# Input gates of an attention LSTM computed two steps at a time and spread over partitions by way of DRAM

**Trace summary.** One profiled execution on the slowest core, in us unless ns is written; L12 is line 12 of the kernel. 1 busy time (PEld: TensorE's weight loads), 2 busy tenths in 40 slices (PEclk: granted clock), 3 DMA queues, 4 the chain that ended last, 5 costly groups with the idle time before them and its releaser, 6 DMA issues.

```text
span 1204.4 us, 76185 instructions
## 1 busy us (share of the span) xinstructions
PE 1137.7 (94%) x34490; PEld 789.5 (66%) x34490; DVE 684.7 (57%) x3223; ACT 474.0 (39%) x1677; POOL 239.7 (20%) x584
## 2 busy tenths in 40 slices
PE   4999999999999999999999999999999999979998
PEld 2667677676677667767677667667767767644443
DVE  4455555555455555555555555555545555439998
ACT  1333333333333333333333333333333333329887
POOL 1011111111111111111111111111111111018997
PEclk9999999999999999999999999999999999979999
DMA  5000000000000000000000000000000000001222
GB/s 225 5 14 13 13 12 13 13 14 11 13 14 13 11 13 13 13 12 13 13 14 13 11 14 13 10 14 13 14 11 13 13 13 11 8 22 45 71 77 73
DMA packets 25459, 28.15 MB, mean 23 GB/s; under 512 B 3248, under 2 KB 20016, under 8 KB 24624
## 3 DMA queue, kind: packets, MB, share of 16 engines
q1 hardware_dynamic: 24416, 21.84, 5.6%
q10 hardware_dynamic: 720, 1.44, 0.3%
HBM read 19.08 MB, written 4.19 MB: 19 GB/s over the span
## 4 chain that ended last, share of the span: by engine, by line
PE 85%; DVE 6%; ACT 4%; issue 3%; DMA 1%; POOL 0%; SPq 0%; POOLq 0%; DVEq 0%
PE bank L753 23%; PE bank L778 19%; PE bank L879 9%; PE bank L733 9%; PE bank L771 8%; PE bank L722 5%; PE bank L725 4%; ACT tg L409 4%; DVE masked L528 3%; DVE aw L541 2%; PE bank L793 1%; PE bank L786 1%; PE bank L742 1%; DMA xa<-in_x_tbd 1%; PE bank L761 1%
## 5 line engine op out<-in xcount | busy, mean ns | idle before, releaser
L778 PE MATMUL bank<-vals,aw 128*2 128x128 f32 (+3 forms) x8192 | 298.7, 273 | 1.4 <-issue 1.4
L753 PE MATMUL bank<-keys,hT 128*8 128x154 f32 (+3 forms) x8192 | 292.0, 294 | 0.0
L753 PEld LDWEIGHTS bank<-keys,hT 128*8 128x8 f32 (+3 forms) x8192 | 202.0, 88 | 60.3 <-DVE hT L548 0.2
L778 PEld LDWEIGHTS bank<-vals,aw 128*8 128x8 f32 (+3 forms) x8192 | 203.2, 88 | 5.8 <-issue 3.6
L404 ACT ACTIVATE expo<-masked,neg_max 128x154 f32<-128x154 f32 x256 | 108.6, 424 | 202.3 <-DVE neg_max L528 202.3
L418 ACT ACTIVATE ctx_attn<-bank,bo 128x32 f32<-128x32 f32 x256 | 73.5, 287 | 279.7 <-PE bank L786 272.1
L557 DVE TENSOR_SCALAR vs<-bank,rden 128x128 f32<-128x128 f32 x256 | 89.9, 351 | 112.0 <-PE bank L778 95.8
L541 DVE TENSOR_TENSOR aw<-bank,cst 128x64 f32<-128x64 f32 x256 | 57.5, 225 | 134.4 <-PE bank L764 134.2
L528 DVE CUSTOM_DVE_ANT_0 masked<-bank,cst 128x154 f32<-128x154 f32 x256 | 81.6, 319 | 75.9 <-PE bank L753 69.8
L326 POOL TENSOR_SCALAR ve<-mv 128x1 f32<-128x1 f32 x64 | 14.2, 221 | 517.6 <-DVE mv L471 517.6
L733 PE MATMUL bank<-wg,ctx_attn 128*32 128x128 f32 x2032 | 112.4, 284 | 4.3 <-issue 1.5
(11 more groups left out here) (101 smaller groups left out, 1629.6 us busy)
## 6 DMA issues: line engine op xcount, KB each, us to landing
ctx_attn<-in_ctx_dup SPq DMA_DIRECT2D x4, 1024.0 KB, 12.6
xb<-in_x_tbd SPq DMA_DIRECT2D x64, 64.0 KB, 1.8
xo<-in_x_tbd SPq DMA_DIRECT2D x16, 256.0 KB, 2.7
out<-res SPq DMA_DIRECT2D x16, 256.0 KB, 2.0
xa<-in_x_tbd SPq DMA_DIRECT2D x63, 64.0 KB, 1.8
wf<-in_w_gates ACTq DMA_DIRECT2D x1, 832.0 KB, 12.0
ew<-in_expert_w SPq DMA_DIRECT2D x1, 512.0 KB, 15.2
bi<-in_b_ih ACTq DMA_DIRECT2D x1, 256.0 KB, 3.6
```

The costliest lines, as they stand in the source:

```text
L753: last = mm(ps_row[g][rows_of(j, width), :], pair_of(hT[g], j * NP + i, i), keys[:, g * J * NP + j * NP + i, :], start=(i == NP - 1), stop ...
L778: last = mm(ps_val[g][rows_of(j, width), :], pair_of(aw[g], j * NP + i, i), vals[:, g * J * NP + j * NP + i, :], start=False, stop=(i == 0 ...
```

**Starting point.**

| what | value |
|---|---|
| time, median of 3 | 1194.89 us |
| profiled execution: its own time | 1206.15 us |
| profiled execution: span | 1204.4 us |
| PE busy | 1137.7 us, 94% |
| PEld (weight loads) busy | 789.5 us, 66% |
| DVE busy | 684.7 us, 57% |
| ACT busy | 474.0 us, 39% |
| PE share of the chain that ended last | 85% |
| "issue" share of that chain | 3% |
| granted TensorE clock, mean | 0.992 |

**Computes.**

```python
def attend(h):
    q = h @ Wq.T
    scores = jnp.einsum('bc,bsc->bs', q, context)
    alpha = jax.nn.softmax(scores, axis=-1)
    ctx = jnp.einsum('bs,bsc->bc', alpha, context)
    return jnp.tanh(jnp.concatenate([ctx, h], axis=-1) @ Wout.T + b_out)

def step(carry, x_t):
    h, c, attn = carry
    inp = jnp.concatenate([x_t, attn], axis=-1)
    gates = inp @ W_ih.T + b_ih + h @ W_hh.T + b_hh
    i, f, g, o = jnp.split(gates, 4, axis=-1)
    c = jax.nn.sigmoid(f) * c + jax.nn.sigmoid(i) * jnp.tanh(g)
    h = jax.nn.sigmoid(o) * jnp.tanh(c)
    out = attn_out = attend(h)
    return ((h, c, attn_out), out)

x = x + scan(step, layernorm(x))          # 128 steps
y = layernorm(x)
gates = softmax(top2(mean_t(y) @ gate_w.T + gate_b))
x = x + sum_e gates[e] * gelu(y @ expert_w[e].T + expert_b[e])
```

**Patch.** The x term and the bias for two steps and both groups are now one product with 128 rows (two steps by 64 sequences) and 512 gate columns, in two halves of 256 columns, in every even step and two pairs of steps ahead. ScalarE copies it to SBUF, one transfer writes it to DRAM, and four read it back so that each quarter of the gate columns lands on its 32 partitions. In every step ScalarE copies each group's 128 by 128 block into its gate bank, behind that group's `c_tanh`; the terms of h and attention are added to what stands there. The attention's PSUM region moves from the gate banks to the banks of the scores, the product of h with the output weights becomes `h_out`, for group 0 behind the first of its value products, and the layer norm pieces move to other steps.

```diff
+        ps_atT = [bank[2 + g][:, 384:384 + NB] for g in range(G)]
+        ps_xg = bank[7][:, :]
...
+            def spread(n):                                    # SyncE
+                sp.wait_ge(s_xe, n + 1)
+                if n >= 2:
+                    for g in range(G):
+                        sp.wait_ge(s_in[g], 2 * n - 2)
+                sp.dma_start(x_dram[n % 2, :, :], x_rows[:, :]).then_inc(s_xd[n % 2], 16)
+                sp.wait_ge(s_xd[n % 2], 16 * (n // 2 + 1))
+                for q in range(J):
+                    sp.dma_start(x_gates[n % 2][32 * q:32 * q + 32, :, :],
+                                 x_dram[n % 2, :, 128 * q:128 * q + 128].rearrange("(u b) h -> b u h", b=NB))\
+                        .then_inc(s_xg[n % 2], 16)
...
+            def place_x_gates(t, g):                          # ScalarE
+                if t % U == 0:
+                    act.wait_ge(s_xg[t // U % 2], SPREAD * (t // U // 2 + 1))
+                if t >= 1:
+                    act.wait_ge(s_tg, 2 * t - 1 + g)
+                act.copy(ps_gates[g], x_gates[t // U % 2][:, t % U * G + g, :]).then_inc(s_in[g], 1)
...
             for t in range(T):                                # ScalarE
+                n = t // 2
                 gates_tanh(2 * t, 0)
                 if t >= 1:
                     attn(2 * t - 1, t - 1, 1)
                 c_tanh(2 * t, 0)
+                if t + 1 < T:
+                    place_x_gates(t + 1, 0)
                 gates_tanh(2 * t + 1, 1)
                 c_tanh(2 * t + 1, 1)
-                if t % 2 == 0 and t // 2 + 1 < STEPS2:
-                    copy_xT(t // 2 + 1)
-                if t % 2 == 1 and t >= 5:
-                    store_z(t // 2 - 2)
+                if t + 1 < T:
+                    place_x_gates(t + 1, 1)
+                if t % 2 == 1 and n >= 2:
+                    store_z(n - 2)
                 exps(2 * t, 0)
                 exps(2 * t + 1, 1)
+                if t % 2 == 0 and n + 2 < STEPS2:
+                    copy_x_rows(n + 2)
+                if t % 2 == 1 and n + 3 < STEPS2:
+                    copy_xT(n + 3)
                 attn(2 * t, t, 0)
...
+            def x_gate_rows(n, half):                         # TensorE
+                if half == 0:
+                    pe.wait_ge(s_xc, n + 1)
+                    if n >= 1:
+                        pe.wait_ge(s_xe, n)
+                to, part = ps_xg[:, 256 * half:256 * half + 256], slice(2 * half, 2 * half + 2)
+                mm(to, ones[:, :], b3[:, part, :, :].rearrange("p q m h -> p (q m h)"), start=True, stop=False,
+                   skip_group_check=True)
+                last = mm(to, xT[n % 2][:, :], wg[:, 0, part, :, :].rearrange("p q m h -> p (q m h)"),
+                          start=False, stop=True, skip_group_check=True)
+                if half == 1:
+                    last.then_inc(s_xp, 1)
...
             for t in range(T):                                # TensorE
+                n = t // 2
                 ka, kb = 2 * t, 2 * t + 1
                 if t >= 1:
                     attn_gates(ka, t, 0)
-                    h_uses(1, False)
+                    h_gates(t, 1)
+                    h_out(1)
                     transpose_attn(kb - 2, 1)
-                if t + 1 < T:
-                    pe.wait_ge(s_tg, ka + 1)
-                    x_gates(t + 1, 0)
+                if t % 2 == 1 and n + 3 < STEPS2:
+                    transpose_x(n + 3)
+                if t % 2 == 1 and n >= 2:
+                    transpose_z(n - 2)
+                if t % 2 == 0 and n + 2 < STEPS2:
+                    x_gate_rows(n + 2, 0)
                 if t >= 1:
                     attn_gates(kb, t, 1)
-                if t % 2 == 0 and t // 2 + 1 < STEPS2:
-                    transpose_x(t // 2 + 1)
-                if t % 2 == 0 and t >= 2:
-                    transpose_y(t // 2 - 1, t // 2 - 2)
-                if t % 2 == 1 and t >= 5:
-                    transpose_z(t // 2 - 2, t // 2)
-                if t + 1 < T:
-                    pe.wait_ge(s_tg, kb + 1)
-                    x_gates(t + 1, 1)
+                if t % 2 == 1 and n >= 1:
+                    transpose_y(n - 1)
+                if t % 2 == 0 and n + 2 < STEPS2:
+                    x_gate_rows(n + 2, 1)
                 scores(ka, 0)
                 scores(kb, 1)
                 transpose_exp(ka, 0)
-                h_uses(0, t == T - 1)
+                if t + 1 < T:
+                    h_gates(t + 1, 0)
                 tail_values(ka, 0)
-                values(0, (3, 2))
+                values(0, (3,))
+                h_out(0)
+                values(0, (2,))
                 transpose_exp(kb, 1)
```

More of the change, by code:

```diff
@@ L38 @@
 FV = FG - 1
+SPREAD = 16 * J
 C_ID = 0
@@ L48 @@
 C_ONE = C_BIG + PC
-C_ALL = C_ONE + NB
+C_ALL = C_ONE + 128
 SLOT = (1, 2, 3, 0)
@@ L77, in constants @@
             c[32 * j + 1 - half:32 * j + R:2, C_BIG + col] = BIG
-    c[[0, 32, 64], C_ONE:C_ONE + NB] = 1
+    c[[0, 32, 64], C_ONE:C_ONE + 128] = 1
     return c
@@ L122, in xattn_moe @@
         b3 = sb("b3", [128, J, 4, 32], BF16)
-        ones = sb("ones", [128, NB], BF16)
+        ones = sb("ones", [128, 128], BF16)
         onesf = sb("onesf", [B, 128], F32)
@@ L159, in xattn_moe @@
         xT = [sb(f"xT{n}", [128, U * B], F32) for n in range(2)]
+        x_rows = sb("x_rows", [128, J * 128], F32)
+        x_gates = [sb(f"x_gates{n}", [128, U * G, 128], F32) for n in range(2)]
+        x_dram = nc.dram_tensor("x_gate_rows", (2, 128, J * 128), F32, kind="Internal").ap()
         y = sb("y", [128, D], F32)
@@ L185, in xattn_moe @@
         ps_gates = [bank[g][:, 0:128] for g in range(G)]
-        ps_atT = [bank[g][:, 128:128 + NB] for g in range(G)]
+        ps_atT = [bank[2 + g][:, 384:384 + NB] for g in range(G)]
         ps_row = [bank[2 + g][:, 0:PC] for g in range(G)]
@@ L190, in xattn_moe @@
         ps_xT = bank[6][:, 0:128]
-        ps_y = bank[7][:, 0:128]
-        ps_zT = bank[7][:, 128:256]
+        ps_zT = bank[4][:, 128:256]
+        ps_y = bank[5][:, 128:256]
+        ps_xg = bank[7][:, :]
         s_kw = sem("kv_weights_loaded")
@@ L232, in xattn_moe @@
         s_xc = sem("ln1_copied")
+        s_xp = sem("x_gates_summed")
+        s_xe = sem("x_gates_copied")
+        s_xd = [sem(f"x_gates_in_dram{n}") for n in range(2)]
+        s_xg = [sem(f"x_gates_spread{n}") for n in range(2)]
+        s_in = [sem(f"x_gates_placed{g}") for g in range(G)]
+        s_go = sem("gate_banks_opened")
         s_xb = sem("xb_loaded")
@@ L288, in load_xa @@
                 sp.dma_start(xa[:, :], x_tb[n * 128:(n + 1) * 128, :]).then_inc(s_xa, 16)
+            def spread(n):
[9 more added lines that the diff above has]
+                        .then_inc(s_xg[n % 2], 16)
             load_xa(1)
             load_xa(2)
+            spread(0)
+            load_xa(3)
+            spread(1)
             for n in range(STEPS2):
+                if n + 4 < STEPS2:
+                    load_xa(n + 4)
+                if n + 2 < STEPS2:
+                    spread(n + 2)
                 if n >= 1:
@@ L295, in _ @@
                     sp.dma_start(xb[:, :], x_tb[n * 128:(n + 1) * 128, :]).then_inc(s_xb, 16)
-                if n + 3 < STEPS2:
-                    load_xa(n + 3)
             def load_x(tile):
@@ L334, in rstd2, with add_z @@
                 pool.tensor_tensor(rs2[:, :], ve2[:, :], mhalf[:, :], ALU.pow).then_inc(s_ys, 1)
+            def add_z(n):
                 pool.wait_ge(s_z, n + 1)
@@ L341, in _ @@
                 pack_tails(g)
-            rstd1(1)
-            rstd1(2)
+            for n in range(1, 4):
+                rstd1(n)
             for n in range(STEPS2):
-                if n + 3 < STEPS2:
-                    rstd1(n + 3)
-                rstd2(n)
+                if n >= 2:
+                    add_z(n - 2)
+                if n + 4 < STEPS2:
+                    rstd1(n + 4)
+                if n >= 1:
+                    rstd2(n - 1)
+            add_z(STEPS2 - 2)
+            rstd2(STEPS2 - 1)
+            add_z(STEPS2 - 1)
             pool.wait_ge(s_gv, 5)
@@ L386, in store_z, with copy_x_rows @@
                          ps_zT.rearrange("p (u b) -> p u b", u=U)).then_inc(s_zc, 1)
+            def copy_x_rows(n):
+                act.wait_ge(s_xp, n + 1)
+                if n >= 1:
+                    act.wait_ge(s_xg[(n - 1) % 2], SPREAD * ((n - 1) // 2 + 1))
+                act.copy(x_rows[:, :], ps_xg).then_inc(s_xe, 1)
             copy_xT(0)
@@ L400, in _ @@
                 act.activation(to, part, ACT.Copy, scale=-0.5).then_inc(s_kc, 1)
+                if n == 4:
+                    copy_x_rows(0)
+                    copy_xT(1)
+                if n == 8:
+                    copy_x_rows(1)
+                    copy_xT(2)
             def exps(k, g):
@@ L407, in gates_tanh @@
             def gates_tanh(k, g):
-                act.wait_ge(s_gates, k + 1)
+                if k < G:
```

(100 more changed lines are left out.)

**Forecast.** A chain between TensorE and the other engines was taken to bound the steps: 13 us lost in steps, about 2 ahead, about 3 back, giving 1207 us. Predicted 1206, 8 in 10 between 1184 and 1222; chances 0.28 faster, 0.19 same, 0.53 slower.

**After the run.** New time over old: 0.9947, so faster.

The kernel after takes 1188.12 us (median of six runs, 1186.27 to 1189.92), the kernel before beside it 1195.56 us (1192.59 to 1197.45). The ratio is 0.9947, with a 95% interval of 0.9922 to 0.9972: faster by half a per cent, where slower by one had been forecast.

The account below looks back on a forecast made before the run.

Parts of the forecast that it names:

- A gain of the data chain, the rival: Theory B of the experiments: gain from the chain or the stages around the steps, not from instruction number; no chance given.
- the scores were held up by group 1's x gates: In the step shown, group 0's scores start at 716.02 behind 0.29 us of x gates, though h is ready at 715.71.
- odd steps would gain 0.14 to 0.2 us: In odd steps group 0's scores can start when h is ready, gaining some 0.14 to 0.2 us.
- even steps would have group 1's gates and group 0's scores some 0.1 us later: In even steps half 0 and a whole-array load idling 0.20 us put both 0.1 us later than now.
- the 0.53 to 0.58 counted: Estimated TensorE time in us for each half of the new product, all of it in even steps.
- moving group 0's product of h behind the first value products costs 0.13 us in each step: `h_out` of group 0 leaves a wait and lengthens the value products; 0.13 of its loads' 0.24 us counted as lost.
- the forecast loss of 0.2 us for two steps: Sum over the 128 steps: even steps lose about 0.23 us, odd ones about even, so 64 x 0.2 = 13 us.
- ScalarE's copies push a tanh by under 0.1 us: ScalarE's copies of 0.28 us mostly find idle time; one may push group 1's tanh by under 0.1.
- the stage ahead of the steps costs 2 us more: Ahead of the 128 steps, four halves of the new product are added, costing about 2 us.
- the last term: With fewer instructions some of TensorE's issue gaps go, giving about 3 us back.
- the two mis-sized terms: The `h_out` cost of 0.13 us in every step, and the about 3 us back from fewer issue gaps.

**Why the prediction was wrong.**

The main cause of the gain is that TensorE has 8% fewer instructions (63,612 in place of 68,980) and less often stands still in the middle of its work with no semaphore to wait for. Such stops in the 127 steps came to 19.2 us before and 3.4 after, and the time that the steps take beyond their undisturbed (median) length, the excess, fell from 21.9 to 4.3 us. That its next instructions have not arrived is inferred: all 40 stops of over 0.2 us in before end 2.2 to 3.0 us behind the start of an instruction packet. That the number of instructions sets these stops is shown by experiments in both directions. With 20 tiny products added to every step of the new kernel, at places where TensorE waits, the medians of every leg of the step stayed and the time rose from 1188.1 to 1210.3 us (on a chip where the kernel before took 1199.9 in place of 1195.6). The chip does not explain it: on that same chip the new kernel with only its product of group 0's h moved back took 1179.6 us, with 3.1 us of stops. The same products added to the kernel before cost 56 us, and its stops grew to 69.8 us. With nothing but the bias products left out of it, it took 1186.6 us in place of 1204.8, some 6 us of this by shorter undisturbed steps, and its excess was 8.5 us. A gain of the data chain, the rival, is excluded by the steps' own medians: two undisturbed steps have become 0.04 us longer. Nor is it a gain of the other stages. In the profiles these are 3.2 us shorter together, but before had two stretches of 3.4 us there, at 25.2 and 1062.9 us, with a granted clock of 0.51 and 0.50, which after did not have; an estimated 1.7 us each, half of the stretch, account for the difference.

The prediction went point by point as follows.

- That the scores were held up by group 1's x gates, and that odd steps would gain 0.14 to 0.2 us there, was right: the scores start 1.55 us behind group 0's gate tanh in place of 1.80, at once when h is ready. Of these 0.25 us, 0.15 reach the products behind them, since VectorE works on group 1's scores first, and those come only 0.11 us earlier.
- That even steps would have group 1's gates and group 0's scores some 0.1 us later was right in kind: 0.16 us for the gates and 0.06 for the scores. Each half of the new product took about 0.65 us, more than the 0.53 to 0.58 counted. The whole-array load of half 1, behind the quarter products of group 1's gates, waits 0.20 us, as counted. The Trainium skill (TensorEngine Tiling (Array Packing), Key Properties) says that a change of tiling mode drains the engine; the trace agrees, with 0.20 us idle behind gate products of 128 columns (matmuls of 0.43 us for eight) and 0.04 behind products of 32 columns (0.25 us for eight), ahead of half 0.
- That moving group 0's product of h behind the first value products costs 0.13 us in each step was mis-sized: the run of values grew by 0.06 us (0.55 to 0.61), and with the product put back steps were 0.065 us shorter. About half of its eight loads' 0.24 us was taken as its cost, but in the timeline the loads run beside the matmuls ahead of them. This term was counted in all steps, 0.26 us for two, and measured some 0.12; that is most of the way from the forecast loss of 0.2 us for two steps to the measured one of 0.04 us, 2 us in all in place of 13.
- That ScalarE's copies push a tanh by under 0.1 us was right: in odd steps group 1's tanh stands at 1.19 us, as before.
- That the stage ahead of the steps costs 2 us more was about right. In the profiles the first tanh comes at 41.38 and 40.96 us, but before's execution had TensorE's clock at half from 25.2 to 28.6 us; in the run of before with added products, without that, it came at 39.43 us, so the change costs about 1.5 there (1.5 to 2.4 by all four executions of the new kernel and its variants).
- The step that failed most was the last term: "with fewer instructions some of the issue gaps go, about 3 us back". It was 17.6 us in the profiles. In the medians it is some 9 to 10, worked out and not seen: 7.4 us of gain, with 2 us lost in the steps' chain and up to 1.5 ahead of them, and about 1 us won back behind them. The page of before gave issue as 3% of the chain, 36 us. It is of two kinds, which the prediction did not tell apart: in the waits of TensorE's loads from 100 to 1000 us, some 23 us were the 0.2 us ahead of whole-array loads, and 16 us were stops in the middle of products. And 3 us is 8% of the 36, which is the share of the instructions that go, while the excess falls several times as steeply.

Without the two mis-sized terms the forecast would have been faster: 2 us of chain and 2 us ahead of the steps against some 9 to 10 us of instruction gaps.

What stays open: how much a given instruction costs by its place. The new kernel with 20 products added has no more instructions than the kernel before and a larger excess, 31.7 against 21.9 us. Eight of the added products stand at the end of the values, in the dense stretch; with 8 products in the longest wait alone the excess was 11.0 us. Number and density were not told apart any further, and the new kernel with the 8 products was measured on a chip where before took 1204.8 us. That the 33 MB of new transfers slow the instruction packets is not seen: a packet took 0.97 us in the new kernel and 1.11 before (medians), and the largest excess, 81 us, came in a kernel without these transfers.

**What to carry to other kernels.**

Where a tuned kernel issues many small products, count instructions as well as time: pick out the steps longer than the median and look for gaps that no semaphore ends, in the middle of one product's loads. If there are any, turning many small matmuls into a few wide ones can pay even where the columns stay the same and the data chain gets no shorter. And price a moved instruction by how the row that it joins grows, not by the length of its own load.

**What the runs showed of the hardware.**

- TensorE's instructions come in packets of 16,384 bytes, one for about every 255 instructions. A step of 7.85 us uses more than two of them (before: 3.78 us from one to the next). The stops of over 0.2 us end 2.2 to 3.0 us behind a packet's start in before, and 2.2 to 3.2 us in all seven kernels.
- The loss grows much faster than the number of instructions: 66,932, 68,980 and 74,076 instructions gave an excess of 8.5, 21.9 and 81 us (stops of 5.2, 19.2 and 69.8 us) in kernels that differ in little else, each profiled once.
- In the stage ahead of the steps, TensorE's granted clock fell to about half for 3.4 us in two executions, before's and that without the bias products, shortly behind a wait of TensorE for VectorE, of 2.60 and 2.71 us; in that of before with products added, where this wait was 2.10 us, it stayed at 1.00. The windows of before (us, busy time and instructions of each engine, granted clock, DMA share, GB/s) show the fall, and 1.00 ahead of it and behind it:

```profile
21.00:24.00 3.00, 0.45 (x2) 0.00 (x0) 1.43 (x5) 0.60 (x1) 0.79 (x2) 1.00 0.00 0
25.20:28.60 3.40, 3.40 (x18) 1.80 (x18) 0.68 (x1) 0.60 (x1) 0.00 (x0) 0.51 0.00 0
29.00:39.00 10.00, 10.00 (x106) 5.48 (x105) 3.36 (x5) 2.92 (x5) 0.00 (x0) 1.00 0.00 1
```

A clock of 0.51 is the lower level, 1.2 GHz, for nearly the whole of that stretch. The kernel after, whose VectorE does the next layer norm behind the first copies of values, waited 0.51 us at the same place and kept the full clock.
